# A decoder block on one core: the second norm taken by quads inside the recurrence stage, with factors by GpSimd's power and the weights' rounding on ScalarE

**Profiler page.** The page is one execution under the profiler, slowest core; times in us unless marked ns, Lnnn a source line. Parts: engine busy times, 40 slices in busy tenths (PEclk is TensorE's granted clock), DMA queues, the critical chain, the costliest instruction groups (busy, mean ns, idle before and its releaser), DMA issues. The chain is left out here.

```text
span 298.9 us, 4639 instructions
## 1 busy us (share of the span) xinstructions
PE 222.8 (75%) x1291; PEld 157.8 (53%) x1299; DVE 247.6 (83%) x617; ACT 164.5 (55%) x393; POOL 176.6 (59%) x242
## 2 busy tenths in 40 slices
PE   0785359998669999994599998887859437776473
PEld 0542344457569999994355655545335214444371
DVE  4577999997998999997277979999987888899952
ACT  1399557964127364555332545280148932999754
POOL 7135017786858777740299999599886467301110
PEclk9999576999999999999589999999979985999857
DMA  7570000000000000000010000000000000001011
GB/s 196 142 218 15 20 2 0 1 2 2 0 0 2 2 0 3 0 4 0 2 33 14 25 9 18 11 0 0 0 1 3 0 1 0 0 21 35 18 37 35
DMA packets 10865, 6.53 MB, mean 22 GB/s; under 512 B 2237, under 2 KB 10199, under 8 KB 10841
## 3 DMA queue, kind: packets, MB, share of 16 engines
q1 hardware_dynamic: 10840, 6.24, 7.5%
HBM read 5.19 MB, written 1.05 MB: 21 GB/s over the span
## 5 line engine op out<-in xcount | busy, mean ns | idle before, releaser
L386 POOL TENSOR_TENSOR zv<-zv 128x512 f32<-128x512 f32 x32 | 39.9, 1268 | 1.3
L338 POOL TENSOR_TENSOR kq<-rotT,hb_col 64x1024 f32<-64x1024 f32 x16 | 30.3, 1893 | 11.6 <-PE bank L1221 8.8
L1300 PE MATMUL bank<-zv,upper 128*128 128x512 f32 x64 | 32.1, 613 | 2.9 <-POOL zv L386 2.9
L1361 PE MATMUL bank<-vc,w 128*128 128x512 f32 x32 | 18.8, 672 | 13.8 <-DVE rotT L1049 13.8
L980 DVE TENSOR_TENSOR zv<-bank,zv 128x512 f32<-128x512 f32 x32 | 21.0, 682 | 6.3 <-PE bank L1300 6.1
L420 POOL TENSOR_SCALAR hdq<-hm,wsc 128x1 f32<-128x1 f32 x16 | 4.5, 284 | 32.8 <-DVE hm L1059 32.8
L604 ACT ACTIVATE zv<-bank 128x128 f32<-128x128 f32 x16 | 4.4, 275 | 35.3 <-DVE zv L970 17.9
L1309 PEld LDWEIGHTS bank<-ident,zv 128*128 128x128 f32 x128 | 17.2, 200 | 11.2 <-DVE zv L986 6.9
L885 DVE TENSOR_TENSOR kq<-bank,rotT 64x512 f32<-64x512 f32 x32 | 21.9, 686 | 1.0 <-PE bank L1193 0.4
L1221 PE MATMUL bank<-kq 128*128 128x128 f32 x128 | 17.3, 278 | 6.5 <-DVE kq L885 6.5
L397 POOL TENSOR_SCALAR bcs<-x,mv,rstd 128x128 f32<-128x128 f32 x16 | 13.1, 832 | 13.6 <-DVE rstd L1031 13.6
(11 more groups left out here) (247 smaller groups left out, 698.1 us busy)
## 6 DMA issues: line engine op xcount, KB each, us to landing
x<-in_x_dram SPq DMA_DIRECT2D x4, 256.0 KB, 3.5
hbs_row<-in_ctxT_dram SPq DMA_DIRECT2D x16, 64.0 KB, 1.9
out_dram<-xo SPq DMA_DIRECT2D x8, 128.0 KB, 1.8
w<-in_w_dram SPq DMA_DIRECT2D x2, 256.0 KB, 3.0
hb_row<-in_hb_row_dram SPq DMA_DIRECT2D x1, 260.0 KB
hbs_row<-in_hbs_row_dram SPq DMA_DIRECT2D x1, 260.0 KB
w_big<-in_w_big_dram SPq DMA_DIRECT2D x1, 256.0 KB, 2.9
w_q<-in_w_q_dram SPq DMA_DIRECT2D x1, 256.0 KB, 2.8
```

The lines of the kernel that those rows point to most:

```text
L338: gp.tensor_tensor(kq[rows, :, n % 2, :].rearrange("p (k h) s -> p k h s", k=2), rotT[rows, :, n, :].unsqueeze(2).broadcast_to([D - 2 * RO ...
L386: gp.tensor_tensor(outer[:, n % 2, half_, :].rearrange("p r (h e) -> p r h e", e=XE), keys[:, half_].unsqueeze(3).broadcast_to([128, XE // ...
L1300: pe.matmul(bank[4 + 2 * (n % 2) + i][:, :], upper[:, :], half_.rearrange("p r d -> p (r d)"), start=True, stop=True).then_inc(s["csum_psu ...
L1361: pe.matmul(bank[2 + m % 3][:, :], w1[:, c * 128:c * 128 + 128], xdT[:, QUAD * g:QUAD * g + QUAD, :].rearrange("p b s -> p (b s)"), start= ...
```

**Old kernel.**

- time, median of 3 runs: 301.21 us (299.67 to 301.59)
- the profiled execution's own time: 300.78 us
- its span, first to last instruction: 298.9 us
- busy PE / DVE / ACT / POOL: 222.8 / 247.6 / 164.5 / 176.6 us
- mean granted TensorE clock: 0.908

**Task.**

```
x = x + attn(layernorm(x))            # gated linear recurrence, 4 heads of 64, state 128
x = x + xattn(layernorm(x), context)  # retention with xPos, 16 heads of 8
x = x + ffn(layernorm(x))             # quantised 128 -> 512 -> 128

layernorm(x) = (x - mean) / sqrt(var + 1e-5)

attn:  state_t = alpha_t state + beta_t (v k)_{t-1} + gamma_t (v k)_t ;  y_t = state_t q_t + D v_t
       y = y / sqrt(mean(y*y) + 1e-5) * out_norm_w * silu(z) ;  return y @ W_out.T
xattn: q = xpos(query W_Q), k = xpos(key W_K), v = value W_V
       ret = ((q k^T) * decay_mask) v, normed by head ;  return ret * silu(query g_w.T + g_b) @ out_w.T + out_b
ffn:   weight_quant(w): s = 1/clip(mean|w|, 1e-5) ; clip(round(w*s), -1, 1) / s      # ternary
       act_quant(x):    s = 127/clip(max|x|, 1e-5) ; clip(round(x*s), -128, 127) / s
       h = silu(depthwise_conv3(bit_linear(x, w1))) ;  return bit_linear(h, w2)
```

**Patch.**

- The core's program on POOL gets `y_factor` (mean square plus epsilon, then power -0.5) for each quad, in place of ScalarE's square root and VectorE's reciprocal, and `second_factor`, which makes the second norm's factor and shift of one quad in the same way. VectorE gives the variance of a quad (`second_moments`) between the core's first sums.
- ScalarE norms the first quad in steps 11 to 14 of the core. TensorE turns it in step 15 and projects retention's sequences 0 and 1 in step 16, and VectorE does their xPos products in steps 16 and 17.
- The weights' rounding runs on ScalarE as eight operations, one in each of steps 1 to 8.
- The third norm's factor is one POOL power; the ten operations of the Newton chain on VectorE go.
- Order: the first steps of the feed-forward net are written out, with the third norm of the last quad and `magnitudes` at other places; `turned_back` goes ahead of `rounded`.

```diff
+            def y_factor(g):                       # POOL
+                quad = slice(QUAD * g, QUAD * g + QUAD)
+                gp.wait_ge(s["y_sq"], QUAD * g + QUAD)
+                gp.tensor_scalar(ystd[:, quad], ssy[:, quad], 1.0 / DI, EPS, ALU.mult, ALU.add).then_inc(s["yv_ready"], 1)
+                gp.wait_ge(s["yv_ready"], g + 1)
+                gp.tensor_tensor(yr[:, quad], ystd[:, quad], nwt[:, 3], ALU.pow).then_inc(s["yr_ready"], 1)
+                gp.wait_ge(s["yr_ready"], g + 1)
+            def second_factor(g):
+                quad = slice(QUAD * g, QUAD * g + QUAD)
+                gp.wait_ge(s["ln2_var"], g + 1)
+                gp.tensor_tensor(rstd[:, 1, quad], nw2[:, quad], nwt[:, 3], ALU.pow).then_inc(s["ln2_pow"], 1)
+                gp.wait_ge(s["ln2_pow"], g + 1)
+                gp.tensor_tensor(nmr[:, quad], mv[:, 1, quad, 0], rstd[:, 1, quad], ALU.mult).then_inc(s["nmr_ready"], 1)
+                gp.wait_ge(s["nmr_ready"], g + 1)
             for n in range(B):                     # POOL, core
+                if n % QUAD == 1 and n >= QUAD:
+                    gp.wait_ge(s["vc_ready"], 2 * n)
+                    y_factor(n // QUAD - 1)
+                if n % QUAD == 2 and n >= 2 * QUAD:
+                    gp.wait_ge(s["vc_ready"], 2 * n)
+                    second_factor(n // QUAD - 2)
                 if n + 1 < B:
                     constant_channels(n + 1)
                 scale_values(n)
+            gp.wait_ge(s["vc_ready"], 2 * B)
+            second_factor(NQ - 2)
+            y_factor(NQ - 1)
...
             def third_norm(g):                     # POOL
                 gp.wait_ge(s["ln3_rstd"], g + 1)
+                gp.tensor_tensor(rstd[:, 2, QUAD * g:QUAD * g + QUAD], nwt[:, g % 2], nwt[:, 3], ALU.pow).then_inc(s["ln3_pow"], 1)
...
-            stream_bias(0)
             for n in range(B):                     # POOL, retention
                 xpos_sum(n)
                 outer_product(n)
+                if n == 0:
+                    second_factor(NQ - 1)
+                    stream_bias(0)
...
-            third_norm(3)
-            quantised(3)
             for n in range(B):
                 output_scale(n)
+                if n == 0:
+                    third_norm(3)
+                if n == 2:
+                    quantised(3)
...
             for n in range(B + 3):                 # ACT, core
                 if n + 1 < B:
                     decays(n + 1)
+                if 1 <= n <= 8:
+                    ternary(n - 1)
                 if 1 <= n <= B:
                     y_squares(n - 1)
-                    if n % QUAD == 0:
-                        y_norm(n // QUAD - 1)
...
+                if 11 <= n < 11 + QUAD:
+                    xn2(n - 11)
+                if n == B - 1:
+                    act.wait_ge(s["gram_psum"], B)
+                    xn2T_copy(0)
+                if n >= B + 1:
+                    values_kept(n - B - 1)
...
-            for n in range(B + 5):                 # DVE, core
+            for n in range(B + 3):
                 if n < B:
                     weights(n)
                 if n + 1 < B:
                     rotated_channels(n + 1)
                 if 1 <= n <= B:
                     gated_values(n - 1)
-                if n % QUAD == 1 and n >= QUAD and n <= B + 1:
-                    y_factor(n // QUAD - 1)
-                if n >= 5:
+                if 5 <= n < B + 1:
                     first_sum(n - 5)
+                    if n >= 2 * QUAD and n % QUAD == 0:
+                        second_moments(n // QUAD - 2)
+                if n >= B and n < B + 2:
+                    xpos(n - B)
+                if n == B + 2:
+                    for m in range(B - QUAD, B):
+                        first_sum(m)
+                    second_moments(NQ - 1)
-                if n == 1:
-                    link(ve.tensor_scalar(w1[...], w1[...], wrc[:, 0:1], MAGIC, ALU.mult, ALU.add))
...
-            mean_var(1)
-            recip_std(1)
...
-                var, y, t = nwt[:, 0], nwt[:, 1], nwt[:, 2]
-                link(ve.tensor_scalar(var, mv[:, 2, quad, 1], 1.0 / D, EPS, ALU.mult, ALU.add))
-                link(ve.tensor_scalar(nwi[...], var.bitcast(mybir.dt.int32), 1, None, ALU.logical_shift_right))
...
-                for i in range(3):
-                    link(ve.tensor_tensor(t, y, y, ALU.mult))
...
+                ve.tensor_scalar(nwt[:, g % 2], mv[:, 2, quad, 1], 1.0 / D, EPS, ALU.mult, ALU.add).then_inc(s["ln3_rstd"], 1)
...
             conv_sides(0)                          # DVE, feed-forward net
             second_sum(2)
+            conv_sides(1)
             third_moments(2)
             group_factor(NQ - 1)
-            for k in range(-HC, B + 2):
-                if k == -3:
-                    magnitudes(2)
-                if k == -2:
-                    second_sum(3)
-                    third_moments(3)
-                if k == 0:
+            conv_sides(2)
+            conv_sides(3)
+            second_sum(3)
+            magnitudes(2)
+            conv_sides(4)
+            for k in range(B + 2):
+                if k == 2:
                     magnitudes(3)
                 if 0 <= k < B:
                     hidden_scale(k)
+                if k == 0:
+                    third_moments(3)
                 if k + 5 < B:
                     conv_sides(k + 5)
...
+                if n == B - 1:                     # PE, core
+                    xn2_turned(0)
                 if 1 <= n <= B:
                     weighted_values(n - 1)
+                if n == B:
+                    pe.wait_ge(s["wv_ready"], 1)
+                    qkv(0)
+                    qkv(1)
```

More of the change, by code:

```diff
@@ L134, in bass_decoder_block @@
         nmr = sb("nmr", [128, B])
-        eps = sb("eps", [128, 5])
+        nw2 = sb("nw2", [128, B])
+        eps = sb("eps", [128, 7])
         tp = sb("tp", [128, B, H])
@@ L139, in bass_decoder_block @@
         wme = sb("wme", [128, 2])
+        wmn = sb("wmn", [128, 1])
         wrc = sb("wrc", [128, 2])
@@ L192, in bass_decoder_block @@
             gvar_psum hT_psum h_psum h_scale h_small hc1_ready hc2_ready hc_ready hdq_ready hm_ready
[L193 to L202, removed]
+            hqT_psum hqT_ready hro_ready hsl_ready kq_ready kqp_ready kv_psum lam_ready ln2_pow
+            ln2_var ln3_pow ln3_rstd ln_mv ln_stats ln_std mb_ready mb_t memset_done nm_ready
+            nmr_ready o_kept o_psum outer_ready pad_set part_ready pr_abs pr_ready prod_ready q_psum
+            q_small qk_ready qk_t qs_ready ret_kept ret_psum rg_ready rotT_psum rotT_ready rot_cos
+            rot_ready rot_sin rr_ready rrs_ready rsd_ready rsq_ready shift_psum sin_ready small
+            sp_abs sp_exp sp_u stored tern_t tp_tanh val_ready vc_ready w0_loaded w1_loaded
+            w2_loaded w_abs w_sum w_tern wgt_ready wme_ready wout_ready wv_ready wv_sum x1_ready
+            x2_ready x3_ready xb_ready xdT_psum xdT_ready xd_ready xn2T_kept xn2T_psum xn2_ready
+            xnT_fetched xnT_kept xnT_psum xnT_ready xn_ready xo_psum xo_ready xr_ready y_psum
+            y_ready y_sq ygT_psum ygT_ready yg_ready yr_ready yv_ready zv_ready
         """.split()
@@ L289, in _ @@
             gp.memset(feat[:, :, 2 * ROT:NF], 1.0).then_inc(s["memset_done"], 1)
+            gp.memset(nwt[:, 3], -0.5).then_inc(s["memset_done"], 1)
             def keep_normed(g, first):
@@ L357, in _ @@
             gp.wait_ge(s["dcoef_ready"], 1)
+            gp.wait_ge(s["memset_done"], 3)
             for n in range(B):
+                if n % QUAD == 1 and n >= QUAD:
[4 more added lines that the diff above has]
+                    second_factor(n // QUAD - 2)
                 if n + 1 < B:
@@ L393, in third_norm @@
                 gp.wait_ge(s["ln3_rstd"], g + 1)
+                gp.wait_ge(s["memset_done"], 3)
+                gp.tensor_tensor(rstd[:, 2, QUAD * g:QUAD * g + QUAD], nwt[:, g % 2], nwt[:, 3], ALU.pow).then_inc(s["ln3_pow"], 1)
+                gp.wait_ge(s["ln3_pow"], g + 1)
                 due(gp, s["xr_ready"], QUAD * (g - 1))
@@ L545, in out_kept @@
                 act.activation(osum[:, n, :], bank[7][:, 0:D], ACT.Copy).then_inc(s["o_kept"], 1)
[L547 to L551, removed]
             def decays(n):
@@ L563, in y_squares, with ternary @@
                 act.activation(junk2[:, n % QUAD, :], y[:, n, :], ACT.Square, accum_out=ssy[:, n:n + 1]).then_inc(s["y_sq"], 1)
[L565 to L570, removed]
-                    if n % QUAD == 0:
-                        y_norm(n // QUAD - 1)
[L573 to L578, removed]
+            def ternary(k):
+                w, i = (w1, 0) if k < 4 else (w2, 1)
+                act.wait_ge(s["wme_ready"], 1)
+                due(act, s["tern_t"], k - k // 4)
+                if k % 4 == 0:
+                    ins = act.activation(w[...], w[...], ACT.Identity, scale=wrc[:, i:i + 1], bias=eps[:, 2:3])
+                elif k % 4 == 1:
```

(166 more changed lines are left out.)

4 lines of the change are left out of this document (removed).

**Estimate beforehand.** The prediction took TensorE's waits to bound the core, and VectorE and GpSimd, both nearly full, retention's loop. Gains of 5 + 9 + 7 less 1 lost made 20 us, giving 281 us, range 274 to 290.

**Effect.** Change in run time: -4.1%.

The changed kernel takes 288.50 us (median of 4 runs, 287.41 to 290.96), beside 301.40 us for the kernel before on the same chip: ratio 0.959, 95% interval 0.951 to 0.967, 12.9 us less. On a second chip it took 289.97 us beside 301.60 us, ratio 0.960 (0.957 to 0.964). The forecast was 281 us, range 274 to 290. The profiled execution after took 290.96 us, the slowest of the four, with a span of 289.0 us and a granted clock of 0.914.

What follows compares the result with a forecast made beforehand.

Steps and rivals of the forecast that it cites:

- the core: Core: gram products wait less once rounding leaves VectorE, gain 5 us; GpSimd waiting for squares of y loses 1 us.
- the feed-forward net: Ahead of the feed-forward net: Newton operations gone for two quads, with the new order of first steps, gain 4 us.
- retention's loop: Retention's loop: Newton operations leave VectorE while GpSimd takes over the power, gain 1.5 us for each of two quads.
- the seam: Between core and retention: first outer products start 10.5 us sooner, about 1.5 us lost behind them, gain 9 us.

**Why the time fell, and by less than forecast.**

**The outcome.** The kernel became 12.9 us faster (288.5 beside 301.4 us), where 20 us were forecast. The measured time lies in the forecast range of 274 to 290 us near its upper end: the direction and the terms of the core and of the feed-forward net held, retention's loop brought next to nothing instead of 3 us, and the largest term, the seam between the core and retention, came out at 2.3 us instead of 9. The largest single cause of the gain is the weights' rounding taken off VectorE: with it alone put back the kernel took 295.35 us (ratio 0.982, 0.976 to 0.987), 5.3 us above a kernel timed beside it that keeps the rounding on ScalarE, lacks only the early projections, and ties with the changed kernel (ratio 0.962 beside 0.960, 0.957 to 0.964). The second is the third norm's power in place of eleven small operations of VectorE: with those put back the time rose by 3.1 us, to 293.06 us. These two make 8.4 us; no single run isolates the rest. In the two traces of the changed kernel, laid over that of the kernel before from the first gram products on, the whole gain up to the last sequences is 9.5 and 11.1 us: 3.6 in the core, 2.3 from the core's last gram products to retention's second outer products, -0.9 and 1.0 in retention's loop, 4.4 and 4.1 behind it. The two chips' medians give 12.9 and 11.6 us. Both traces are of the slowest execution timed on their chip, so the difference is not put down to a stage.

**The core: right in sum, and both of its terms larger.** The forecast took 5 us for the rounding and gave 1 us back for GpSimd waiting and working on the new factors. Before, three rounding operations in each of two steps stood ahead of VectorE's channels for the next gram products. The timelines of VectorE (first and last operation of the first three) and of TensorE in the kernel before:

```profile
76.19 2.20 DVE L950 TENSOR_SCALAR w<-w,wrc 128x512 f32<-128x512 f32 x1
79.18 0.72 DVE L952 TENSOR_SCALAR w<-w,wme 128x512 f32<-128x512 f32 x1
81.87 1.16 PE L1221 MATMUL bank<-kq 128*128 128x128 f32 x8 [2.96 <-DVE kq L885]
```

The sixth gram products start 5.7 us sooner behind the first, and the ten steps behind them take 42.1 instead of 40.0 us: net 3.6 us. Most of the loss of 2.1 us sits in two steps of 4.8 instead of 4.0 us. Just ahead of each, GpSimd makes a factor of y in one step and a second norm's factor in the next, at 1.0 us for each power. The timelines of GpSimd and of TensorE for the first of them, where the gram products start when the channels end:

```profile
103.68 1.02 POOL L363 TENSOR_TENSOR yr<-ystd,nwt 128x4 f32<-128x4 f32 x1
108.29 1.01 POOL L370 TENSOR_TENSOR rstd<-nw,nwt 128x4 f32<-128x4 f32 x1
109.66 1.89 POOL L340 TENSOR_TENSOR kq<-rotT,hb_col 64x1024 f32<-64x1024 f32 x1
```

```profile
106.88 1.16 PE L1281 MATMUL bank<-kq 128*128 128x128 f32 x8
111.65 1.13 PE L1281 MATMUL bank<-kq 128*128 128x128 f32 x8 [0.51 <-issue]
```

ScalarE took the rounding without harm: its eight operations take 0.6 to 0.8 us each, and the eight table loads of 1.28 us that square root and exponential caused in the core before are down to one. The Trainium skill, page "ScalarE: Activation LUTs", section "What ACT_TABLE_LOAD costs", gives about 1283 ns for the load itself; the trace agrees, 1283 ns. Inside the core those loads lay off the chain, since TensorE was busy 9.95 of 10 us. At its end one stood in the way: before, TensorE waited 2.31 us there for a copy that ScalarE made behind the load for the last square root. Its going is part of the 2.3 us of the seam below and was not measured alone.

**The seam: this step failed, at both of its terms.** The forecast took two things on the time scale of the kernel before, that is with the core's own gain counted apart. The first outer products would start near 139 us, 10.5 us sooner, since GpSimd needed behind the last squares of y only the factor of y and an xPos sum; and about 1.5 us of this would be lost behind them. That makes 9 us. (From 149.88 to 139 it is 10.9 us; the forecast used 10.5.) The trace does show 138.69 us for the start, but the 3.6 us of the core are in that figure. Behind the core's last gram products the first outer products start 10.0 instead of 17.4 us later: 7.4 us sooner and not 10.5. What the forecast left out is GpSimd's order there: the second norm's factor of the third quad stands ahead of the factor of y, and it waits for VectorE's variance. The timelines of ScalarE and of GpSimd in the changed kernel, with the end of the last squares first:

```profile
133.49 0.19 ACT L594 ACTIVATION_READ_ACCUMULATOR junk<-zv 128x1 f32 x1
135.15 1.01 POOL L370 TENSOR_TENSOR rstd<-nw,nwt 128x4 f32<-128x4 f32 x1 [3.88 <-DVE nw L962]
136.53 0.19 POOL L361 TENSOR_SCALAR ystd<-ssy 128x4 f32<-128x4 f32 x1
```

The squares are done at 133.68 us and the work on the factor of y begins at 136.53, 2.85 us later. No run tried the two factors in the other order, so what that would bring stays open.

The loss behind the first outer products was mis-sized as well: 5.1 us instead of 1.5. With the start 7.4 us sooner, 2.3 us remain. Between the first and the second outer products GpSimd waits 1.95 us for the last quad's variance, makes its factor (1.02 and 0.20 us), adds the bias to the first quad (1.26 us), and the xPos sum takes 1.18 instead of 0.73 us. The bias sum had been free before, since it lay in an idle stretch of GpSimd (145.47 us, with the first xPos sum only at 149.08 us), and the forecast took no account of it. The wait is partly made by the early start itself: VectorE's sums for the last quad, which that variance needs, run beside GpSimd's outer products, and three of the four take 0.83 to 0.99 us instead of 0.34. With the early projections taken back, and the last quad's factor and the first bias sum put ahead of the first xPos sum, the kernel took 290.01 us, ratio 0.962 (0.958 to 0.965) beside 0.960 (0.957 to 0.964): the early start of the outer products is worth nothing that can be measured.

**Why the lost time could not simply be had back.** With the last quad's factor and the bias sum moved elsewhere the second outer products started 4.4 us sooner, the fourth 1.5 us sooner, and the time fell by 1.2 us at the median, with overlapping intervals (288.79 us); its trace was 2.8 us shorter up to the last sequence than that of the changed kernel on the same chip. The factor's 1.2 us remained, and two of VectorE's small operations took 1.12 and 1.19 us beside GpSimd, where they take 0.16 and 0.17 us otherwise. That TensorE's clock was to blame was ruled out: with TensorE kept busy in the idle stretch its granted clock from 150 to 155 us was 1.00 instead of 0.59 and 0.66 in the changed kernel's two traces, the outer products started where they had, and the kernel took 289.71 us, 0.3 us from 289.97. In the changed kernel the four matmuls of one running sum took 3.78 us behind 4.73 us of idle time and 1.88 us once the granted clock was 1.00 again. The Trainium skill, page "TensorE: Matmul & The Clock Gate", section "What's actually happening", says that the default state is throttled and activity releases it; the trace agrees. That slow stretch cost the kernel nothing that its time shows.

**Retention's loop: mis-sized.** The forecast took 1.5 us for each of two quads because Newton's operations leave VectorE. GpSimd is busy 9.8 of 10 us in most of the loop, and its power takes the place of its wait: with Newton's operations back, the last outer products started 0.2 us later. What the loop gained or lost beyond that (-0.9 and 1.0 us in two traces) is not larger than the difference of the two traces.

**Ahead of the feed-forward net: right in sum.** 4 us were forecast for the two last quads and the new order, and 4.1 and 4.4 us were measured from the last outer products to the last maximum. The forecast counted ten Newton operations; the trace has eleven between 244.98 and 247.12 us, and the 2.1 us of the chain stand. The first maximum comes 12.5 and 14.1 us sooner, some 3 us of which are lost again in the net's first steps. There VectorE waits 1.33 us for the third norm of the last quad, which GpSimd now makes later in the net:

```profile
243.03 3.15 POOL L430 TENSOR_SCALAR bcs<-x,mv,rstd 128x128 f32<-128x128 f32 x4
246.20 0.69 DVE L1097 TENSOR_REDUCE am<-bcs 128x4 f32<-128x512 f32 x1 [1.33 <-POOL bcs L430]
```

With Newton's operations back, this stretch was still 1.9 us shorter than in the kernel before, so about that much belongs to the rest of the change. The new order is the likely cause; it was not undone alone, so this is argued and not shown.

**What to carry to other kernels.**

An early start of a pipelined loop is worth what its slowest engine can use: look at the second and the fourth pass of the loop, not the first, and add up everything that this engine must do between them, with the work that lay in its idle time before. Small operations moved to an in-order engine that sets the pace must be counted there (1.0 us for a power of 128x4), however much they free elsewhere: in retention's loop the power brought 0.2 us, though 2.1 us of VectorE's chain went for each quad. Their place in the queue counts too, since what stands behind one that waits is late with it. Work taken off an engine that holds up a chain of steps, and given to one with slack, came through whole: 5.7 us in the trace, 5.3 us in the time.

**What the runs showed of the hardware.**

- GpSimd's power on 128x4 float32 takes 1.01 to 1.03 us, against 0.19 to 0.20 us for a product or a multiply-add of the same size: the power, not the launch of an instruction, is what costs.
- VectorE's operations can take much longer beside GpSimd's, and not by their size: a sum of two tensors in SBUF took up to 0.99 instead of 0.34 us, a 128x4 one 1.12 instead of 0.16 us, a 128x4 product with a constant 1.19 instead of 0.17 us, while the statistics of 128x128 beside it stayed at 0.29 us. It does not happen each time: the 128x4 difference just ahead of the two slow ones took 0.15 us, with GpSimd's outer products running as well. The Trainium skill, page "GPSIMD Engine Reference", section "1. Specifications", says that the SBUF interfaces are shared with VectorE and that contention comes with VectorE's instructions that have two inputs there or run in a two-port mode. The traces agree for the slow sums, which have two inputs, and for the statistics; the product with a constant has one input, and no row shows in which mode it ran.
